# A cap on the indirect stores of y in flight: two, in place of any number

### Which function is being tuned?

```python
x = layernorm(x + attention(x, Wq, bq, Wk, bk, Wv, bv, Wo, bo))      # causal, 16 heads
y = x.reshape(4096, 256)
scores = sigmoid(y @ gate_w)
_, selected = top_k(scores + expert_bias, 2)
top = take_along_axis(scores, selected, 1)
top = top / (top.sum(-1, keepdims=True) + 1e-20)
shared = silu(y @ shared_gate_w) * (y @ shared_up_w) @ shared_down_w
comb = zeros((4096, 16)).at[arange(4096)[:, None], selected].add(top)
for e in range(16):
    g, u = split(y @ experts_gate_up[e], 2, axis=-1)
    routed = routed + comb[:, e:e + 1] * (silu(g) * u @ experts_down[e])
out = layernorm(y + shared + routed)
```

### What was edited?

Before, each store raises one of eight semaphores, by section, by first or second expert and by half; SyncE waits for all of its section's four, and GpSimd waits for a half's first stores before it writes the second destination words. After, all stores of y raise two semaphores in turn, and before each store GpSimd waits until the store two before it has landed. SyncE waits for the counts of both. The wait ahead of the new destination words is left out of the code.

```diff
+IN_FLIGHT = 2
...
-            scattered = [[[sem(f"scattered{g}_{j}_{q}") for q in range(2)] for j in range(TOPK)]
-                         for g in range(SECTIONS)]
+            scattered = [sem(f"scattered{k}") for k in range(IN_FLIGHT)]
...
-                    for j in range(TOPK):
-                        for q in range(2):
-                            sp.wait_ge(scattered[g][j][q], 16 * SEC_TILES[g] // 2)
+                    for k in range(IN_FLIGHT):
+                        sp.wait_ge(scattered[k], 16 * len(range(k, TOPK * TILE_AT[g + 1], IN_FLIGHT)))
...
                     if j == 1 and first == 0:
-                        pool.wait_ge(scattered[g][0][q], 16 * SEC_TILES[g] // 2)
                         write_ids(1, t, t + SEC_TILES[g] // 2)
                         pool.wait_ge(ids_written, 2 * g + q + 2)
+                    at = TOPK * TILE_AT[g] + i
+                    wait_count(pool, scattered[at % IN_FLIGHT], 16 * (at // IN_FLIGHT))
                     pool.indirect_dma_start(
                         out=y_sorted[g], out_offset=bass.IndirectOffsetOnAxis(ap=row_of[:, j, t:t + 1], axis=0),
-                        in_=y_rows_all[:, t, :], in_offset=None).then_inc(scattered[g][j][q], 16)
+                        in_=y_rows_all[:, t, :], in_offset=None).then_inc(scattered[at % IN_FLIGHT], 16)
```

### Where does the old version spend its time?

How to read it: one execution, slowest core, us unless ns; L and a number is a source line. 1 busy time by engine, 2 the same in 40 slices (tenths; PEclk the granted TensorE clock), 3 DMA queues, 4 the chain that set the end, 5 groups by cost and what they waited for, 6 DMA issues and landing times. The chain is left out here.

```text
span 944.0 us, 17419 instructions
## 1 busy us (share of the span) xinstructions
PE 837.3 (89%) x5250; PEld 464.7 (49%) x5251; DVE 646.6 (68%) x1747; ACT 485.0 (51%) x728; POOL 342.8 (36%) x464
## 2 busy tenths in 40 slices
PE   7969799999999999999999998999548779999920
PEld 4544444343444433444434433896315658888820
DVE  6428799999999999999999950687316112236775
ACT  3523266666766667665666665565111234444444
POOL 3422322211122111122111222764755455565573
PEclk9979989999999999999999998999858989999965
DMA  9774853567754477553555002361222345557856
GB/s 286 199 187 153 184 70 49 110 115 136 107 89 87 61 136 134 69 108 40 59 69 69 1 2 68 92 198 47 106 96 85 120 134 158 166 166 232 260 194 211
DMA packets 90442, 114.60 MB, mean 121 GB/s; under 512 B 9232, under 2 KB 70928, under 8 KB 90384
## 3 DMA queue, kind: packets, MB, share of 16 engines
q1 hardware_dynamic: 74176, 85.22, 43.0%
q0 software_dynamic: 7680, 21.11, 6.2%
q10 hardware_dynamic: 8528, 7.50, 2.4%
HBM read 62.74 MB, written 50.66 MB: 120 GB/s over the span
## 5 line engine op out<-in xcount | busy, mean ns | idle before, releaser
L684 ACT ACTIVATE work<-ps 128x1024 f32<-128x1024 f32 (+3 forms) x384 | 294.0, 809 | 160.9 <-PE ps L751 158.5
L655 POOL TENSOR_SCALAR_AFFINE_SELECT work<-work 128x512 f32<-128x512 f32 x128 | 81.2, 635 | 369.7 <-ACT work L684 369.7
L358 DVE TENSOR_REDUCE m_neg<-ps 128x1 f32<-128x512 f32 (+2 forms) x304 | 195.0, 684 | 10.5 <-PE ps L334 5.7
L354 DVE CUSTOM_DVE_ANT_0 ps<-ps,wgu 128x384 f32<-128x384 f32 (+1 forms) x256 | 154.4, 649 | 16.1 <-PE ps L334 15.4
L334 PE MATMUL ps<-stacks 96*128 96x512 bf16 (+3 forms) x528 | 145.0, 330 | 1.9 <-DVE m_neg L358 1.1
L751 PE MATMUL ps<-stacks 99*128 99x512 bf16 (+3 forms) x528 | 127.3, 331 | 7.1 <-PEq L394 5.0
L1044 POOL DMA_INDIRECT z_back<-v_home,home x96 | 92.3, 962 | 72.9 <-issue 42.9
L766 PE MATMUL ps<-work,vg 128*32 128x512 f32 (+3 forms) x1056 | 111.9, 501 | 0.3 <-POOL work L655 0.2
L1456 PE MATMUL ps<-wgu,work 128*128 x384 | 95.6, 394 | 6.1 <-issue 4.4
L1293 DVE TENSOR_TENSOR work<-work,ps 128x256 f32<-128x256 f32 x48 | 20.2, 421 | 111.8 <-ACT work L1118 92.4
L334 PEld LDWEIGHTS ps<-stacks 96*128 96x128 bf16 x528 | 49.6, 98 | 93.4 <-DVE m_neg L358 31.1
(11 more groups left out here) (142 smaller groups left out, 1166.7 us busy)
## 6 DMA issues: line engine op xcount, KB each, us to landing
stacks<-qk_parts SPq DMA_DIRECT2D x132, 128.0 KB, 6.7
work<-y_sorted SPq DMA_DIRECT2D x48, 260.0 KB
qk_parts<-work SPq DMA_DIRECT2D x32, 384.0 KB, 2.9
y_sorted<-wgu SPq DMA_DIRECT2D x7, 1560.0 KB, 8.0
work<-z_back SPq DMA_DIRECT2D x32, 256.0 KB
wgu<-qk_parts SPq DMA_DIRECT2D x60, 128.0 KB, 6.5
work<-in_xT SPq DMA_DIRECT2D x8, 512.0 KB, 4.7
work<-in_x SPq DMA_DIRECT2D x8, 512.0 KB, 3.9
```

Of the source, the lines that this page charges most:

```text
L354: dve.tensor_tensor_reduce(out=scores, in0=scores, in1=wide_mask[:, CH - w:], scale=-1.0, scalar=-NEG, op0=ALU.add, op1=ALU.min, accum_out ...
L358: dve.tensor_reduce(dst, ps[:, bank, 0:heads * w].rearrange("p (h k) -> p h k", h=heads), AX.X, ALU.max, negate=True).then_inc(reduced, 1)
L655: pool.affine_select(out=blk_, in_=blk_, compare_op=ALU.is_ge, fill=0.0, base=0, pattern=[[0, GH], [1, P]], channel_multiplier=-1).then_in ...
L684: act.activation(probs[:, s + 2 * pair:s + 2 * pair + 2, off:CH], ps[:, SCORE_BANK + 2 * pair:SCORE_BANK + 2 * pair + 2, off:CH], ACT.Exp, ...
```

### What were the times without the change?

| | before |
|---|---|
| time, median of 3 runs | 947.06 us (939.2 to 948.93) |
| the profiled execution | 945.78 us, span 944.0 us |
| mean granted TensorE clock | 0.942 |
| PE busy | 837.3 us (89%) |
| DVE busy | 646.6 us (68%) |
| ACT busy | 485.0 us (51%) |
| POOL busy | 342.8 us (36%) |
| indirect stores of y (L1036) | 64, 62.7 us busy, 980 ns each |
| experts' first matmul (L1446) starts | 725.47 us |
| first send home (L1044) starts | 743.87 us |
| software DMA queue | 7680 packets, 21.11 MB, 6.2% of 16 engines |

### What was predicted before the run?

The prediction took section 0's store burst to be on the path, starving instruction fetches and holding ScalarE. Its 2.8 us stretch, with section 1's 1.1 us mostly hidden, made 947 + 3 = 950 us; range 928 to 964 us, 8 in 10.

### What happened to the run time?

New time over old: 0.9878, so faster.

Ten runs of the changed kernel gave a median of 933.54 us (930.86 to 937.71), ten of the kernel before 945.1 us. The ratio is 0.9878, 95% interval 0.9848 to 0.9908: about 1.2% faster, where no change was forecast. All ratios compare runs in the chip's fast state, and they can differ by some tenths of a per cent from the quotient of the two medians. The profiled execution took 932.92 us, span 931.2 us.

The account below looks back on a forecast made before the run.

Parts of the forecast that it names:

- the side that had been given a chance of 0.26: Whole kernel: faster by over 1%, against 0.5 for within 1% and 0.24 for slower by over 1%.
- the sum: Whole kernel: 947 us plus 3 us for the stretched burst of section 0 gives 950 us, no change.
- the rival named beside it: Section 0's burst: pauses let instruction fetches through, shared work ends early; gain up to 17 us, 930 us; faster had 0.26.
- What bounds the kernel there: Section 0's 40 stores: shared expert's work all but stops, ScalarE idles 34.39 us, two stores are already under way.
- The cost of the cap: Store bursts: 1.34 us a store in place of 1.27, adding 2.8 us in section 0, 1.1 us in section 1.
- a stretched burst then delays ScalarE by its whole stretch: Section 0's burst: ScalarE, idle until 703.90, is released later by all of the burst's added 2.8 us.

### Why was the prediction wrong?

The forecast was no change, 950 us, with 928 to 964 us as its range. The time before was 945.1 us and after 933.54 us: inside the range, on the side that had been given a chance of 0.26. That the range held is no merit of the sum, which had 3 us more where 11.6 us less were measured: the time came out near the 930 us of the rival named beside it.

**What bounds the kernel there: right.** It said that the shared expert's work all but stops while the 40 stores go out, that ScalarE's 34.39 us of idle time lie on the path, and that about two stores are in flight already. The profile of before shows the first two. For the third: with a cap of three in place of two GpSimd waited 0.9 us in all for landings, so hardly more than three were ever under way.

**The cost of the cap: right in kind, too small.** It put 2.8 us on the burst, from 2.67 us for two stores. Measured was 7.0 us (51.0 to 58.0): most stores inside the burst landed 2.3 to 2.8 us after their start, but three of them only after 3.4 to 4.5 us, and twice the next store started only 2.3 and 3.5 us after the one before it.

**The step that failed: "a stretched burst then delays ScalarE by its whole stretch".** It took the stall for one that lasts as long as the burst does, however the stores are spaced. In fact it hangs on the spacing. With a store every 1.31 us on average (51.0 us over 39 gaps) TensorE's semaphore updates, the signals with which it tells the other engines that a result is there, came up to 33 us late; with the cap's 1.49 us on average (58.0 us over 39 gaps) 3 us late at most. The main cause of the measured gain is this: the pauses that the cap puts between GpSimd's indirect stores let TensorE's semaphore updates out, so the shared expert's work ends 36.1 us sooner (687.1 in place of 723.2), and the experts no longer start after it but after the rows, 18.5 us sooner (707.0 in place of 725.5; 4.8 us of it had come about before the first store). Three runs show it. With a cap of three, which makes hardly any pause, the same program took 947.47 us (945.2 us for the kernel before beside it) and ScalarE stood for 35.17 us. With a full stop before each eighth store in place of any cap it took 0.9836 of the time before, with no update of the burst over 1.5 us late. With an iota of 0.31 us after every second store and no landing awaited it took 0.985, with half the lateness; a smaller iota of 0.14 us, which left a store every 1.34 us on average, gave nothing (945.1 us).

The granted clock, which differs too, is not the main cause. Before, TensorE ran at half clock (1.2 GHz) from 676.6 to 700.5 and from 703.9 to 710.7; it had stood idle from 671.9 to 676.7. It was busy for 9.1 and 5.3 us in these stretches, so half of that, some 7 us by this estimate, is the most that the clock added to the 36.1 us.

**The rival named beside it was the right one, with the wrong culprit.** That "the pauses let the fetches through", with up to 17 us of gain and 930 us, was the outcome in all but the name. Its working was met in part by luck: it let the experts start at some 708.5, 701.53 for the first load and some 7 us for the rows; measured were 704.0 and 3.0 us, and it had nothing of the 4.8 us ahead of the first store nor of what is given back below. What ScalarE stood for wasn't instruction fetches. It was released at 703.81 by a semaphore that TensorE's matmuls had been due to raise at 670.2, and all of the updates that were over 2 us late were TensorE's. The packets of the instruction queues that the trace of before has from 560 us to its end took 0.3 to 1.5 us each, but none of them runs between 649.5 and 706.0, so they do not show how a fetch fares within the burst. Whether TensorE's own pauses there (2.12 us at 703.11, in the middle of a group of matmuls) are a fetch or its updates that did not get out, no run shows. The Trainium skill, "Runtime: NRT & Kernel Launch", section "Instruction fetch mechanics", has each sequencer fetch its code in blocks of 16 KiB over a DMA queue of its own; the trace agrees for one of its two instruction queues, with packets of 16,384 bytes at 648.33 and 712.30, which took 1.2 and 1.4 us; those of the other are of 8,192 bytes.

**Where the rest went.** The gain of 32.5 us at the experts' fifth pair (730.6 in place of 763.1) is 12.7 us at the ninth. From 731 to 757 GpSimd sends y's last stores and z_back's in turn, every 1.27 us without a pause, TensorE's updates are up to 22 us late again (9.6 us before), and TensorE is busy for 10 of 28 us. Because the experts start sooner, that mixed run is longer: it joins section 1's burst and makes 22 stores in a row (728.9 to 755.7), where before it was 12 (743.9 to 758.0). Busy time of each engine after, by stretch:

```profile
643.00:688.00 45.00, 42.66 (x165) 26.59 (x164) 35.07 (x117) 13.88 (x18) 29.93 (x32) 1.00 0.24 87
688.00:707.00 19.00, 0.00 (x0) 0.01 (x1) 1.12 (x3) 0.00 (x0) 12.57 (x14) 0.59 0.33 107
707.00:733.00 26.00, 25.98 (x132) 22.17 (x132) 5.74 (x22) 10.50 (x21) 14.09 (x17) 0.91 0.56 164
733.00:761.00 28.00, 10.30 (x41) 7.43 (x40) 2.00 (x6) 2.95 (x7) 18.18 (x20) 0.73 0.34 113
```

The columns are the stretch, its us, busy us of TensorE's matmuls, its weight loads, VectorE, ScalarE and GpSimd (with instructions), granted TensorE clock, DMA share, GB/s. With all indirect stores capped the updates of that stretch were on time (0.7 us late at most) and the ninth pair came 21 us sooner, at 745.8: the gain is given back there to the same late updates. But that kernel took 947.38 us, because beside the row loads a store lands up to 3.7 us after its start and GpSimd falls behind: SyncE's wait for section 0's results reached 15.9 us, and the last store home went out 14.7 us after the last expert matmul, in place of 4.7. The cap on section 1's stores did nothing that shows in the time: with section 0 alone capped it was 931.39 us.

Two things are open. The 4.8 us ahead of the first store are a difference of two single executions, some 3 us of it two stretches at half clock that one has and the other has not; how much of the 11.6 us between the medians is of that kind isn't known. And which part of an indirect store (making its descriptors, starting the DMA, its 16 completions) holds TensorE's updates back wasn't tried.

### What carries over to other kernels?

A wait on "remote" or an unknown queue that lasts about as long as another engine's unbroken run of indirect DMAs was here a signal that came late: look up in the semaphore events whose it was, and try a stop in that run before anything is moved. Here a stop after eight stores did as much as a wait before every one, and a limit that doesn't bind (three in flight) did nothing; so judge such a limit by whether it makes pauses, not by its number. Cap only the run that overlaps work on the path: the same cap on every indirect store cost more than it gained, because GpSimd had no time to spare later on.

### What did the runs show of the hardware?

- Indirect stores of 128 rows, issued by GpSimd every 1.27 to 1.30 us without a break, held TensorE's semaphore updates back by up to 33 us; ScalarE's and VectorE's own updates were at most 1.1 us late in the same burst. The late updates came out in the order in which their matmuls had ended: the trace has those over 3 us late at 668.8, 682.8 and 694.0, then at 703.8, 4.8 us after the start of the last store, and five more within 1.1 us of it, the last four of all 0.06 us apart.
- It builds up. Eight stores in a row and a stop of 1.7 to 2.4 us left updates at most 1.5 us late; in the kernel before the first that was over 3 us late came at 668.8, 17 stores into the burst. By the average spacing in the burst of 40 they were late by up to 33 us (1.31 us a store), 27 (1.34), 17 (1.40) and 3 (1.49, the cap). A count alone does not give the lateness: in the kernel before, beside the experts' work, 16 stores in a row from 714.2 went with 5.0 us and 12 from 743.9 with 9.6.
- An instruction of 0.14 us after every second store makes hardly a pause, since 0.30 us stand between two stores anyway (0.03 us a store on average); one of 0.31 us adds 0.1 us a store.
- The Trainium skill, "DMA: Bandwidth & Descriptors", section "Why a DMA increments its semaphore by 16 and not by 1", says that for GpSimd's DMAs all 16 DMA engines post an increment of their own. The trace agrees: the software queue holds 2,560 packets of 4 bytes, 16 for each of the 160 indirect stores. Whether it is these that TensorE's updates stand behind, no run here shows.
